# Per-band convolution and group normalisation of the next four images inside the slots of the middle pipeline

**Trace summary.** One profiled execution on the slowest core, in us unless ns is written; L12 is line 12 of the kernel. 1 busy time (PEld: TensorE's weight loads), 2 busy tenths in 40 slices (PEclk: granted clock), 3 DMA queues, 4 the chain that ended last, 5 costly groups with the idle time before them and its releaser, 6 DMA issues. The chain is left out here.

```text
span 2541.7 us, 37062 instructions
## 1 busy us (share of the span) xinstructions
PE 2215.7 (87%) x12204; PEld 1406.8 (55%) x12204; DVE 1580.6 (62%) x2775; ACT 1303.4 (51%) x1650; POOL 1254.1 (49%) x1035
## 2 busy tenths in 40 slices
PE   3466767369999999999999999999959999999994
PEld 2122222246666667666666667666627666666642
DVE  3478676235565566655665566554424577999988
ACT  0121221026666656666665666666512477777784
POOL 0123312225555555555555555554424587988952
PEclk9988888569999999999999999999965699999997
DMA  2355352401112211222112211210021111333335
GB/s 64 76 135 120 78 128 51 98 1 39 28 34 54 56 34 37 53 56 53 31 40 53 56 34 37 53 34 18 14 71 39 37 37 53 105 95 99 96 93 174
DMA packets 60495, 156.51 MB, mean 62 GB/s; under 512 B 12309, under 2 KB 53850, under 8 KB 53978
## 3 DMA queue, kind: packets, MB, share of 16 engines
q1 hardware_dynamic: 60314, 154.21, 23.3%
HBM read 96.98 MB, written 57.19 MB: 61 GB/s over the span
## 5 line engine op out<-in xcount | busy, mean ns | idle before, releaser
L866 POOL TENSOR_TENSOR root<-var,consts 112x4 f32<-112x4 f32 x112 | 114.0, 1018 | 380.4 <-DVE var L1034 380.4
L1190 PE MATMUL hid_ps<-mid_y,up 98*128 98x448 f32 x672 | 284.1, 559 | 9.0 <-DVE mid_y L1016 6.2
L1251 PE MATMUL yz_ps<-h,down 128*97 128x448 f32 x672 | 274.4, 544 | 1.0 <-DVE x L1040 0.9
L870 POOL TENSOR_TENSOR lo<-sq,hi 97x448 bf16<-97x448 f32 x112 | 115.9, 1035 | 202.8 <-ACT hi L925 202.8
L930 ACT ACTIVATE sq<-x 97x448 f32<-97x448 f32 x112 | 64.7, 577 | 274.7 <-DVE x L1068 274.7
L1474 DVE TENSOR_REDUCE g_top<-g_pre_ps 128x1 f32<-128x1344 f32 x105 | 163.5, 1557 | 67.3 <-PE g_pre_ps L1502 67.2
L1391 POOL TENSOR_TENSOR g_root<-g_var,consts 112x4 f32<-112x4 f32 x105 | 194.9, 1857 | 5.1 <-DVE g_var L1464 5.1
L1093 PEld LDWEIGHTS x_ps<-consts,root 112*97 112x97 f32 x1344 | 167.6, 166 | 49.6 <-issue 45.1
L914 ACT ACTIVATE h<-hid_ps 128x1344 f32<-128x1344 f32 x112 | 144.6, 1291 | 96.5 <-PE hid_ps L1190 95.7
L1381 POOL TENSOR_SCALAR g_h_cut<-g_h 128x448 f32<-128x448 f32 x105 | 144.9, 1380 | 96.8 <-ACT g_h L1422 94.3
L1093 PE MATMUL x_ps<-consts,root 112*97 112x112 f32 x1344 | 187.5, 262 | 3.5 <-POOL root L884 2.9
(11 more groups left out here) (249 smaller groups left out, 5535.2 us busy)
## 6 DMA issues: line engine op xcount, KB each, us to landing
p_x<-in_x SPq DMA_DIRECT2D x48, 392.0 KB, 11.7
xc<-conv_stream SPq DMA_DIRECT2D x16, 1176.0 KB
xin<-in_x SPq DMA_DIRECT2D x16, 1176.0 KB
ffn_stream<-x SPq DMA_DIRECT2D x105, 168.0 KB
g_x<-ffn_stream SPq DMA_DIRECT2D x105, 168.0 KB
g_xf<-ffn_stream SPq DMA_DIRECT2D x105, 168.0 KB, 2.7
out<-g_o SPq DMA_DIRECT2D x105, 168.0 KB, 2.5
conv_stream<-p_conv SPq DMA_DIRECT2D x32, 392.0 KB
```

The lines of the kernel that those rows point to most:

```text
L870: tt(lo2[:, :], sq2[:, :], hi2[:, :], ALU.subtract).then_inc(n2_lo, 1)
L1190: last = mm(hid_ps[:, m, 0:T], up[:, 128 * m:128 * m + 128], y2[0:CX, :], start=True, stop=True)
L1251: last = mm(y_ps[0:CM, 0:T], down[:, m, :], h[:, m, :], start=(m == 0), stop=(m == HB - 1))
```

**Timings so far.**

| what | value |
|---|---|
| median of 3 runs | 2540.72 us (2540.24 to 2545.21) |
| the profiled execution's own time | 2543.48 us |
| its span in the profile | 2541.7 us |
| granted TensorE clock, mean of the span | 0.918 |
| busy share PE, DVE, ACT, POOL | 87%, 62%, 51%, 49% |
| last 40-row tap of `phase1` starts | 428.3 us |

**Reference program.**

```python
x = x + conv_block(_gn(x))                 # _gn: 32 groups of 3 channels, statistics over one image
t = tokens(x)                              # (16, 3136, 96)
t = t + linear_attention(layer_norm(t))
t = t + quantised_ffn(layer_norm(t))       # scales from the largest value of a group of 3 images

def conv_block(x):
    s0, s1, s2 = split(x, 3, axis=1)       # 32 channels each
    s1 = dwconv3x3(s1 + s0, dw_w0, dw_b0)  # depthwise, 9 taps
    s2 = dwconv3x3(s2 + s1, dw_w1, dw_b1)
    x = concat([s0, s1, s2])
    y = channel_attention(layer_norm(x))   # an attention matrix per image, over all its pixels
    x = x + y
    return x + mlp(layer_norm(x))          # 96 -> 384 -> 96, gelu
```

**Patch.**

`phase1` is gone. Its work is cut into bands of 8 rows of four images (28 bands; a band takes 3 slots) and put into the slots of `phase2`, whose first slot is now -71 where it was -12. Block b of four images has its statistics in slots 28b - 71 to 28b - 51, its normalisation from slot 28b - 46, the first convolution in slots 28b - 40 to 28b - 20 and the second 6 slots later. All taps are VectorE instructions of 128 x 448; in each slot there are three places on VectorE with one tap of each convolution. The rings of `xc` and `xin` are by tile and no longer by image (17 and 5 tiles), and SyncE issues all loads and stores by band.

```diff
-            phase1(nc, locals())
         phase2(nc, locals())
...
-    XCI, XII, X3T, Y3T, RT = 3, 2, 21, 12, 16
+    XCR, XIR, X3T, Y3T, RT = 17, 5, 15, 11, 16
+    SXR, XBR, S0R, UR, CR, MR = 3, 2, 4, 3, 2, 2
+    BT = IB * TILES
+    FIRST_CONV = 40
+    BANDS = BLOCKS * TILES
...
-        SLOTS = range(-LT, TT + LF)
+        SLOTS = range(-FIRST_CONV - 31, TT + LF)
...
+        def band_at(s, off):
+
+            b, j = divmod(s + FIRST_CONV - off, BT)
+            return (TILES * b + j // 3, j % 3) if 0 <= b < BLOCKS and j < 3 * TILES else (None, None)
...
+        NORM, XSUM, CONV1, CSUM = -6, -5, 6, 9
+        STATS, GROUPS = -31, -10
...
# SyncE, each slot: 4 loads of one split of a band for the statistics; every third slot 4 loads of a band and
# 3 x 4 stores, the two rows of means; one tile of xc and of xin, as before of whole images
+                def load_stats(k):
+                    b, j = divmod(k, 3 * TILES)
+                    for i in range(IB):
+                        sp.dma_start(sx[SPLIT * i:SPLIT * i + SPLIT, k % SXR, :],
+                                     xd[IB * b + i, SPLIT * (j % 3):SPLIT * (j % 3) + SPLIT, tile(j // 3)]).then_inc(sx_in[k % SXR], 16)
...
# GpSimd, at the end of a slot
+                    n, p = band_at(s, NORM)
+                    if p == 1:
+                        t = n % TILES
+                        pool.wait_ge(normed[1], n + 1)
+                        tt(rows(pad[0], t), rows(pad[0], t), as_rows(s0[:, n % S0R, :]), ALU.add).then_inc(in0, 1)
+                    if p == 2:
+                        pool.wait_ge(normed[1], n + 1)
+                        tt(xb[:, n % XBR, 1, :], xb[:, n % XBR, 0, :], xb[:, n % XBR, 1, :], ALU.add).then_inc(xsum, 1)
+                    n, p = band_at(s, 3)
+                    if p == 0:
...
+                        tt(rows(pad[1], t), rows(pad[1], t), as_rows(cv[0][:, n % CR, :]), ALU.add).then_inc(in1, 1)
+                    if p == 1:
+                        wait_n(pool, m_pe[1], n - UR + 1)
+                        tt(u[:, n % UR, :], s0[:, n % S0R, :], cv[0][:, n % CR, :], ALU.add).then_inc(usum, 1)
...
# ScalarE, after hi2 and before sq3: the rows of means out of PSUM, three normalisations in three slots
+                            ac(mrow[k][:, n % MR, :], sm_ps[0:IB, 0:T], ACT.Identity).then_inc(m_act[k], 1)
...
+                        ac(s0[:, n % S0R, :], xb[:, n % XBR, 0, :], ACT.Identity,
+                           bias=shift[:, 0:1], scale=rstd[:, 0:1]).then_inc(normed[0], 1)
...
# VectorE
+                def tap_of(k, s, off, kw):
+
+                    n, kh = band_at(s, off)
+                    if n is None:
+                        return
...
+                    o, src = as_rows(cv[k][:, n % CR, :]), rows(pad[k], t, kh, kw)
+                    at_ = 3 * kh + kw
+                    wait_n(dve, tap[k], 9 * n + at_)
+                    if at_ == 0:
+                        ins = ts(o, src, taps[:, k, 0:1], tap_b[:, k:k + 1], ALU.mult, ALU.add)
+                    else:
+                        ins = stt(o, src, taps[:, k, at_:at_ + 1], o, ALU.mult, ALU.add)
+                    ins.then_inc(tap[k], 1)
+
+                def pair_of_taps(s, kw):
+                    tap_of(0, s, 0, kw)
+                    tap_of(1, s, CONV1, kw)
...
                         stt(split(kv[:, :, :]), split(kv_e[:, :, :]), 1.0, yz_ps[0:CH, :, 0:4 * C], ALU.min, ALU.max).then_inc(kv_f, 1)
+                    pair_of_taps(s, 1)
                     if has(s):
                         wait(dve, bc1, s + 1)
...
                         ts(var3[:, :], sm_ps[0:CH, VAR:VAR + NCH], 0.0, EPS_LN, ALU.max, ALU.add).then_inc(n3_cp, 1)
+                    pair_of_taps(s, 2)
                     if has(s):
                         wait(dve, app, s + 1)
...
                         tt(y3_t(CM, t), x3_t(all_ch, t), x_ps[0:CM, 0:T], ALU.mult).then_inc(n3_y, 1)
+                    n, p = band_at(s, STATS)
+                    if n is not None:
...
+                        nc.vector.bn_stats(stats[:, p, n % TILES, :], sx[:, k % SXR, :]).then_inc(st_ok, 1)
...
                         stt(x3_t(all_ch, t), x_ps[0:CM, 0:T], proj1_b[:, 0:1], x3_t(all_ch, t), ALU.add, ALU.add).then_inc(f_x4, 1)
...
+                    pair_of_taps(s + 1, 0)
...
# TensorE, in one slot of three (the same again with u and cv[1], CSUM)
+                    n, p = band_at(s, XSUM)
+                    if p == 2:
...
+                        mm(sm_ps[0:IB, 0:T], const("image_mean"), xb[:, n % XBR, 1, :], start=True, stop=False)
+                        mm(sm_ps[0:IB, 0:T], const("image_mean"), xb[:, n % XBR, 2, :], start=False, stop=True).then_inc(m_pe[0], 1)
```

More of the change, by code:

```diff
@@ L98, in constants @@
     k["w2_rows"] = (r < G2 * QGROUPS)[:, None] * 1.0
-    early = [n for n in k if n[:5] in ("group", "w1_me", "w2_me", "image")]
+    early = [n for n in k if n[:5] in ("w1_me", "w2_me")]
     at, where = 0, {}
@@ L692, in phase2 @@
     LT, LG, LF = 12, 11, 11
-    XCI, XII, X3T, Y3T, RT = 3, 2, 21, 12, 16
+    XCR, XIR, X3T, Y3T, RT = 17, 5, 15, 11, 16
[3 more added lines that the diff above has]
+    BANDS = BLOCKS * TILES
+    taps, tap_b = v["taps"], v["tap_b"]
     ctx = ExitStack()
     with ctx:
-        xc = sb(ctx, "xc", [CM, XCI * N])
-        xin = sb(ctx, "xin", [CM, XII * N])
+        pad = [sb(ctx, f"pad{n}", [128, PAD, PAD]) for n in range(2)]
+        sx = sb(ctx, "sx", [128, SXR, T])
+        xb = sb(ctx, "xb", [128, XBR, 3, T])
+        s0 = sb(ctx, "s0", [128, S0R, T])
+        cv = [sb(ctx, f"cv{n}", [128, CR, T]) for n in range(2)]
+        u = sb(ctx, "u", [128, UR, T])
+        mrow = [sb(ctx, f"mrow{n}", [IB, MR, T]) for n in range(2)]
+        stats = sb(ctx, "stats", [128, 3, TILES, 6])
+        mv = sb(ctx, "mv", [128, 3, 2])
+        msq = sb(ctx, "msq", [128, 3])
+        gm = sb(ctx, "gm", [128, 3, 2])
+        gvar = sb(ctx, "gvar", [128, 3])
+        rstd = sb(ctx, "rstd", [128, 3])
+        shift = sb(ctx, "shift", [128, 3])
+        xc = sb(ctx, "xc", [CM, XCR * T])
+        xin = sb(ctx, "xin", [CM, XIR * T])
         x3 = sb(ctx, "x3", [CM, X3T * T])
@@ L745, in turn_ps @@
             return turn_banks[t % 3] if t < LT else z_ps
-        xc_in = [sem(ctx, f"xc_in{i}") for i in range(XCI)]
-        xin_in = [sem(ctx, f"xin_in{i}") for i in range(XII)]
+        xc_in = [sem(ctx, f"xc_in{i}") for i in range(XCR)]
+        xin_in = [sem(ctx, f"xin_in{i}") for i in range(XIR)]
+        sx_in = [sem(ctx, f"sx_in{i}") for i in range(SXR)]
+        xb_in = [sem(ctx, f"xb_in{i}") for i in range(XBR)]
+        s0_st = sem(ctx, "s0_st")
+        cv_st = [sem(ctx, f"cv{n}_st") for n in range(2)]
+        m_st = [sem(ctx, f"m{n}_st") for n in range(2)]
+        border = sem(ctx, "border")
+        st_ok, g_dve, g_pe, g_pow = (sem(ctx, n) for n in ("st_ok", "g_dve", "g_pe", "g_pow"))
+        normed = [sem(ctx, f"normed{a}") for a in range(3)]
+        in0, in1, xsum, usum = (sem(ctx, n) for n in ("in0", "in1", "xsum", "usum"))
+        tap = [sem(ctx, f"tap{n}") for n in range(2)]
+        m_pe = [sem(ctx, f"m_pe{n}") for n in range(2)]
+        m_act = [sem(ctx, f"m_act{n}") for n in range(2)]
         stored = [sem(ctx, f"p2_stored{k}") for k in range(TILES)]
@@ L775, in at, with wait_n @@
             return i * len(order) + order.index(name) + 1
+        def wait_n(eng, s_, n):
+            if n > 0:
+                eng.wait_ge(s_, n)
         def wait(eng, s_, n):
@@ L792, in xc_t, with block_at, uses, rows @@
         def xc_t(rows, t):
-            return xc[0:rows, (t % (XCI * TILES)) * T:(t % (XCI * TILES)) * T + T]
+            return xc[0:rows, (t % XCR) * T:(t % XCR) * T + T]
         def xin_t(t):
-            return xin[:, (t % (XII * TILES)) * T:(t % (XII * TILES)) * T + T]
+            return xin[:, (t % XIR) * T:(t % XIR) * T + T]
+        def band_at(s, off):
+            b, j = divmod(s + FIRST_CONV - off, BT)
+            return (TILES * b + j // 3, j % 3) if 0 <= b < BLOCKS and j < 3 * TILES else (None, None)
+        def block_at(s, off):
+            b, j = divmod(s + FIRST_CONV - off, BT)
+            return b if j == 0 and 0 <= b < BLOCKS else None
+        NORM, XSUM, CONV1, CSUM = -6, -5, 6, 9
+        STATS, GROUPS = -31, -10
+        def uses(n, ring):
+            return n // ring + 1
+        def rows(p, t, kh=1, kw=1):
+            return p[:, ROWS * t + kh:ROWS * t + kh + ROWS, kw:kw + W]
+        as_rows = lambda ap: ap.rearrange("p (h w) -> p h w", w=W)
         def x3_t(rows, t):
@@ new lines, in load_band, with store_split @@
+                def load_band(n):
+                    b, t = divmod(n, TILES)
+                    for i in range(IB):
+                        sp.dma_start(xb[SPLIT * i:SPLIT * i + SPLIT, n % XBR, :, :],
+                                     xd[IB * b + i][:, tile(t)].rearrange("(a c) n -> c a n", a=3)).then_inc(xb_in[n % XBR], 16)
+                def store_split(n, a, src, done):
```

(208 more changed lines are left out.)

262 lines of the change are left out of this document (30 added, 232 removed).

**Forecast.** The prediction took PE (TensorE) to bound the full pipeline, busy 199.75 of 200 us. From 2541 us it took off 230 for the earlier start and added 75 for loaded slots: 2386 us, range 2325 to 2460.

**Outcome.** Faster: a run takes 3.9% less time than it did.

| | before | after |
|---|---|---|
| median | 2542.97 us (4 runs, 2540.24 to 2546.26) | 2444.79 us (4 runs, 2440.28 to 2446.49) |
| ratio | | 0.9612, 95% interval 0.9599 to 0.9625 |
| span of the profiled execution | 2541.7 us | 2444.7 us |
| first `mid_y` of VectorE (slot 1) starts | 539.4 us | 325.3 us |
| last `mid_y` (slot 112) starts | 1844.0 us | 1746.9 us |

The kernel is faster by 3.9%. A slot is one turn of the pipeline, in which it takes in one new tile of 448 pixels. The `mid_y` instruction runs once in each of the slots 1 to 112, so it is the marker of the slots. The full pipeline starts 214.1 us earlier, then takes 1421.6 us instead of 1304.6, 117 us longer, and the last stage is as long as before: -214 + 117 = -97 us.

A forecast was written before the change was run, and what follows sets the result against it.

The forecast's parts named there:

- slot 0 comes 230 us earlier: Start of the kernel: separate stage removed, only block 0 ahead of the pipeline; slot 0 at about 305 instead of 535 us.
- Setup: First part of the start, ahead of the statistics slots: claimed to last to 65 us.
- filling: End of the start: twelve filling slots, which now carry taps too, priced at 80 us.
- The statistics: In the start: 21 statistics slots bound by loading at 133 GB/s, about 45 us.
- the way to the first tap: In the start: the group chain and first normalisations, priced at 20 us.
- the convolution slots: In the start: some 27 slots with up to six taps and one statistics instruction, 95 us.
- a tap of 448 elements takes 0.57 us: VectorE price of a small tap, from 2649 ns for 2240 elements; six take 3.4 us and fit the free 4.7.
- A slower GpSimd and VectorE beside each other: With DVE's fixed order, loaded slots reach 15 us; 70 lose 260 us, total about 2570 us; slower by over 0.2%: 0.06.
- the loaded slots cost 75 us: Full pipeline: about 70 slots carrying taps add 75 us, from matmuls of means and delays.
- Means: Loaded slots: four matmuls per band at about 0.6 us each on PE, the limiting engine, some 40 us in all.
- Delays: Loaded slots: taps at the gaps ahead of y and x make x late, 0.5 us in 70 slots.

**Why the kernel is faster, and why by less than predicted.**

The forecast was 2386 us, a gain of 155; measured were 2444.8 us, a gain of 98 in the medians. The direction and the main mechanism were right, and the time lies in the stated range, but two terms were too hopeful and one cost was not foreseen. Words used below: a slot is one turn of the pipeline (one tile of 448 pixels, 11.8 us before); a tap is one of the nine VectorE multiply-adds of a 3x3 convolution; a row of means is a pair of TensorE matmuls per band of 8 image rows, copied out by ScalarE; the group chain is the row of small dependent steps, once per block of four images, that turns group statistics into scale and shift.

**Main cause of the gain: overlap.** Of four blocks of convolution work all but the first now run mostly while TensorE works on tiles that bound the time anyway. With the same band code and all four blocks put ahead of the pipeline the kernel took 2633.9 us, against 2444.8 with the overlap and 2543.0 before. The overlap is worth 189 us; the new form of the work costs part of that back.

**The step "slot 0 comes 230 us earlier".** The marker instruction of slot 1 came 214 us earlier. Setup (to 66 us) and filling (84 us from the first tile at 231 to slot 0 at 315, 80 predicted) were about right. The statistics took 36 us where 45 were predicted and the way to the first tap 10 instead of 20; the convolution slots took 119 instead of 95 us, from the first tap at 112 to the first tile at 231. VectorE was busy for 109 of these 119 us. 129 taps began in them; at the predicted price they would have taken 74 us, and their durations add up to 103.

**The step "a tap of 448 elements takes 0.57 us".** Wrong. It goes back to 2649 ns for 2240 elements; by length alone that is 530 ns, so only 40 ns were allowed for the part that doesn't depend on length. The median tap took 677 ns. With the old median of 2552 ns the slope is (2552 - 677) / (2240 - 448) = 1.05 ns per element and the part that doesn't depend on length about 210 ns; it is paid five times as often for the same elements. An instruction of the same operation and 448 elements, which adds the projection's bias and the input to x, stood in the old profile with 684 ns and was the better guide. The Trainium skill, in "Vector Engine (DVE) Microarchitecture Reference", section "Rate slope and fixed cost", gives 1.0417 ns per column and about 75 ns per instruction; the slope agrees with this trace, the constant part measured here is larger.

**A slower GpSimd and VectorE beside each other** was named as the way to the other side, slots of 15 us and a time of about 2570 us. It exists, smaller. The mean tap, 752 ns, is above its median; a step of 128 x 3 elements took 1.40 us while GpSimd's additions ran beside it; and GpSimd's second `lo` of a slot (97 x 448) took 1.69 us on average between 600 and 1000 us, where it had taken 1.03. The Trainium skill says in "GPSIMD Engine Reference", section "Specifications", that GpSimd shares its SBUF interfaces with VectorE and contends with instructions that have two SBUF inputs; the trace agrees, since taps and the step of 128 x 3 have two and were stretched, and y with one input in PSUM kept its median of 622 ns. From 1000 to 1200 us GpSimd was busy for 139 of 200 us and VectorE for 157, so neither was full, and a plain slot is 0.4 us longer, not 4.

**The step "the loaded slots cost 75 us".** They cost 117. (A slot before took 11.8 us, not the 11.3 read from 18 instructions in 200 us; the sum did not rest on it.)

- Means: 40 us were predicted, from 0.6 us a matmul. In the profile before, the matmuls of `hid_ps` have a mean of 559 ns, but that is for a record, and a matmul in f32 leaves two: 672 records held TensorE for 284.1 us, 0.85 us for each of 336 matmuls. A pair for the means holds TensorE for 1.66 us. The slots 1 to 71 hold 34 pairs, 56 us. With 8 columns instead of 448 the kernel took 43.6 us less. TensorE was busy for 199.75 of 200 us there before, and slots with one row are 1.8 us longer, so the pair is paid in full.
- Delays: 35 us were predicted, 0.5 us in each of 70 slots, for taps that don't fit their gaps. Plain slots with taps of both convolutions are 0.6 us longer than before. With the taps cut to an eighth of their elements the kernel took 21.3 us less, half of it before slot 1, and these slots stayed as long; but the cut taps were themselves held up beside GpSimd (waits of TensorE for `mid_y` of 23.2 us in all instead of 7.5), so this does not say what the 0.6 us come from, and the price of full taps is 21.3 us or more.
- Not foreseen: the group chain. Two of its three steps ahead of `mid_y` were stretched beside GpSimd, TensorE stopped for 3.4 us, and the next slot ran mostly at the lower of its two clock levels (mean 0.60, that is mostly 1.2 and not 2.4 GHz): slots of 16.6 and 21.0 us instead of 11.6. Without the chains of the last three blocks the kernel took 15.0 us less. The Trainium skill, in "TensorE: Matmul & The Clock Gate", section "HAM oscillation — how this bites in real kernels", tells of waits after which the following work runs at half rate; this trace agrees, and the length of the slow part varied: after the same wait the slot took 15.3 us at a mean clock of 0.89 in two other kernels.
- Also not foreseen: the two rows share one PSUM bank, and in seven slots the second waits 0.8 to 1.0 us until ScalarE's copy of the first is done. With one row moved by two slots, so that they never meet, the kernel took 7.6 us less; in four of the seven slots 2.4 to 2.5 us went away, and about 1.3 came back in each slot that took over the row. The rest of the 7.6 us isn't assigned.

**Open.** With the taps and rows thinned and the three chains left out, 2361.7 us, the first 71 slots are still 50 us longer than before. 27 us lie in the seven slots with both rows. TensorE still waits 19.4 us for `mid_y` in the 71 slots, against 7.5 with the full work, so thinning the taps brought part of the 50 us in itself. What normalisations, additions, statistics and transfers cost, no run separates.

**What to carry to other kernels.**

Moving a stage under one that a single engine bounds pays by what it takes off the front, less every instruction that it puts on that engine. Work on engines with gaps was cheap here, 0.4 us in a plain slot with up to six taps, but not free. Look for the one slot in which several once-per-block steps meet ahead of the instruction that the bounding engine waits for: put them behind it, because the wait is paid and then, in part of the executions for longer, a slower clock as well. That order of the chain was not tried here; leaving the chain out gained 15.0 us. Price a cut-up instruction by one of the new size that is in the trace, and a matmul by the span of its records. And when a piece is thinned to learn its price, look whether the thin piece has a new wait of its own.

**What the runs showed of the hardware.**

- Waits of TensorE inside a nearly full pipeline had unequal consequences. After 1.1 us in slot 31 the kernel with the rows apart ran part of the slot at the lower clock (mean 0.82; an `sm_ps` matmul of 448 columns 1.66 us instead of 0.92), and the changed kernel, with the same wait in the same slot, did not (mean 1.00). After 3.4 us the next slot had a mean of 0.60 in the changed kernel and of 0.89 in two others.
- A VectorE step of three elements per partition took 1.40 us, against 0.16 us at the chain of the first block, while GpSimd's addition of 97 x 448 ran; it ended with that addition (787.93 and 787.91 us).
- VectorE multiply-adds of 128 x 56 elements had a median of 269 ns, and 405 ns on average in slots 1 to 71, beside GpSimd's additions.
- The old kernel's large start and the new one's small pieces differ in transfers too: 60495 packets became 122978 and 156.51 MB became 176.00 MB. No wait of TensorE for a transfer shows in the full pipeline.
